# A graph and product-key layer: the feed-forward row normalization moves to ScalarE, the pair lookup is split in two, the attention inverse is made on 16 rows, and the sum of the weights' parts comes after one sort

## The diff under test

ScalarE makes the normalized rows `y` as `x * rstd + shift`, with the shift from VectorE's negated mean and one GpSimd product, placed ahead of its code copies. The 50 pairs are two sets: 20 that may hold any of the 16 places, and 30 that can only hold the last eight. The denominators are summed into 16 rows (one per head), inverted there, and spread to 128 rows by four matmuls with a 0/1 matrix; VectorE then reads them from PSUM. The inverse stands ahead of the one-hots. In the full iterations `apply_weights` and the neighbours' one-hots follow the first of seven sorts, where they preceded all.

```diff
     PAIRS = ((0, 1), (1, 2), (2, 3), (3, 4), (4, 5), (5, 8), (8, 16))
+    EARLY = ((0, 1, 0, 8), (1, 2, 0, 4), (2, 4, 0, 2), (4, 8, 0, 1))
+    LATE = ((0, 1, 8, 16), (1, 2, 4, 8), (2, 3, 2, 5), (3, 4, 2, 4), (4, 5, 1, 3), (5, 8, 1, 2), (8, 16, 0, 1))
+    CE = sum((i1 - i0) * (j1 - j0) for i0, i1, j0, j1 in EARLY)
+    CL = sum((i1 - i0) * (j1 - j0) for i0, i1, j0, j1 in LATE)
...
-        den, projS = dp[:, 0:4 * T].rearrange("p (g t) -> p g t", g=4), dp[0:T, :]
+        projS = dp[0:T, :]
+        den = arena[0:16, 18400:18400 + T]
...
-        Kb = arena[:, 27832:28344].rearrange("p (g c) -> p g c", g=4)
+        Eh = arena[0:16, 27832:28344].rearrange("p (g c) -> p g c", g=4)
+        Kc = arena[:, 18336:18400].rearrange("p (g h) -> p g h", g=4)
...
-        cirep = arena[0:T, 6144:9344].bitcast(I16).rearrange("p (h c r) -> p h c r", h=H, r=TK)
-        found = cirep
+        early = arena[0:T, 6144:7424].bitcast(I16).rearrange("p (h c r) -> p h c r", h=H, r=TK)
+        late = arena[0:T, 7424:8384].bitcast(I16).rearrange("p (h c r) -> p h c r", h=H, r=TK // 2)
...
+            step(nc.gpsimd.memset(Kc[:, :, :], 0.0))
+            for b in range(4):
+                step(nc.gpsimd.memset(Kc[32 * b:32 * b + 32, :, :].rearrange("p g h -> p (g h)")[:, b::20], 1.0))
+            step(nc.gpsimd.tensor_copy(Eh.rearrange("p g (b c) -> p (g b) c", b=4),
+                                       ident[0:16, 0:16].unsqueeze(2).to_broadcast([16, 16, 32])))
...
                 nc.gpsimd.tensor_tensor(x1rstd[:, ds(m, 1)], x1rstd[:, ds(m, 1)], minus_half[0:T, 0:1], ALU.pow)\
                     .then_inc(yrstd_ready, 1)
+                pool.wait_ge(yrstd_ready, m + 1)
+                nc.gpsimd.tensor_tensor(x1mean[:, ds(m, 1)], x1mean[:, ds(m, 1)], x1rstd[:, ds(m, 1)], ALU.mult)\
+                    .then_inc(yshift_ready, 1)
...
-                for i0, i1 in PAIRS:
-                    n, m = ROWS[i0], i1 - i0
-                    o = ci[:, :, OFF[i0]:OFF[i0] + m * n].rearrange("p h (i j) -> p h i j", j=n)
+                at = 0
+                for i0, i1, j0, j1 in EARLY + LATE:
+                    n, m = j1 - j0, i1 - i0
+                    o = ci[:, :, at:at + m * n].rearrange("p h (i j) -> p h i j", j=n)
+                    at += m * n
                     last = nc.gpsimd.tensor_tensor(
                         o, a[:, :, i0:i1].unsqueeze(3).to_broadcast([T, H, m, n]),
-                        b[:, :, 0:n].unsqueeze(2).to_broadcast([T, H, m, n]), ALU.add)
+                        b[:, :, j0:j1].unsqueeze(2).to_broadcast([T, H, m, n]), ALU.add)
...
             def denominators_out(m, bank=7):
                 act.wait_ge(den_ps, m + 1)
-                act.wait_ge(x1_ready, m + 1)
-                nc.scalar.activation(den, ps[:, bank, 0:4 * T].rearrange("p (g t) -> p g t", g=4), ACT.Copy,
+                act.wait_ge(den_spread, m)
+                nc.scalar.activation(den, ps[0:16, bank, 0:T], ACT.Copy,
                                      bias=EPS_DEN).then_inc(den_out, 1)
...
+            def normalize_rows(n):
+                act.wait_ge(yshift_ready, n + 1)
+                act.wait_ge(yT_ps, n)
+                nc.scalar.activation(y, x1[:, n % 3, :], ACT.Identity, scale=x1rstd[:, n:n + 1], bias=x1mean[:, n:n + 1])\
+                    .then_inc(y_ready, 1)
...
-                nc.scalar.activation(cirep[:, a, :, :], ci[:, a, :].unsqueeze(3).to_broadcast([T, 2, C, TK]), ACT.Copy)\
-                    .then_inc(cirep_ready, 1)
+                nc.scalar.activation(early[:, a, :, :], ci[:, a, 0:CE].unsqueeze(3).to_broadcast([T, 2, CE, TK]), ACT.Copy)
+                nc.scalar.activation(late[:, a, :, :], ci[:, a, CE:C].unsqueeze(3).to_broadcast([T, 2, CL, TK // 2]),
+                                     ACT.Copy).then_inc(cirep_ready, 1)
...
                 affine(n, 2)
                 normalize(n, 3)
+                if n2 is not None:
+                    normalize_rows(n2)
                 if p is None and cur is not None:
                     exponentials(cur)
                 if p is not None:
...
-            def attend(m, need, done):
+            def invert(m):
                 dve.wait_ge(den_out, m + 1)
+                nc.vector.reciprocal(den, den).then_inc(inverted, 1)
+
+            def attend(m, bank=7):
+                dve.wait_ge(den_spread, m + 1)
                 dve.wait_ge(q_loaded, m * 16 + 16)
-                k = done(nc.vector.reciprocal(den, den))
-                need(k)
-                nc.vector.tensor_tensor(pin, qm, den, ALU.mult).then_inc(pin_ready, 1)
+                nc.vector.tensor_tensor(pin, qm, ps[:, bank, 0:4 * T].rearrange("p (g t) -> p g t", g=4), ALU.mult)\
+                    .then_inc(pin_ready, 1)
 
             def sum_up(m, need, done):
                 dve.wait_ge(proj_out, m + 2)
@@ -891,7 +923,7 @@
                 k = done(nc.vector.bn_aggr(mv[:, 0, :], bn[:, 0, :]))
...
-                nc.vector.tensor_copy(x1mean[:, ds(m, 1)], mv[:, 0, 0:1]).then_inc(yvar_ready, 1)
+                nc.vector.tensor_scalar(x1mean[:, ds(m, 1)], mv[:, 0, 0:1], -1.0, None, ALU.mult).then_inc(yvar_ready, 1)
...
-            def norm_x1(n, first=False):
-                if not first:
-                    dve.wait_ge(yT_ps, n)
-                dve.wait_ge(yrstd_ready, n + 1)
-                nc.vector.tensor_scalar(y, x1[:, ds(n % 3, 1), :].rearrange("p a d -> p (a d)"), x1mean[:, ds(n, 1)],
-                                        x1rstd[:, ds(n, 1)], ALU.subtract, ALU.mult).then_inc(y_ready, 1)
...
-                    k = done(nc.vector.tensor_tensor(found[:, g, :, :], cirep[:, g, :, :],
-                                                     place[:, g, :].unsqueeze(2).to_broadcast([T, 4, C, TK]),
+                    nc.vector.tensor_tensor(late[:, g, :, :], late[:, g, :, :],
+                                            place[:, g, TK // 2:TK].unsqueeze(2).to_broadcast([T, 4, CL, TK // 2]),
+                                            ALU.bitwise_xor)
+                    k = done(nc.vector.tensor_tensor(early[:, g, :, :], early[:, g, :, :],
+                                                     place[:, g, :].unsqueeze(2).to_broadcast([T, 4, CE, TK]),
                                                      ALU.bitwise_xor))
                 need(k)
-                for w, m in ((25, 25), (12, 12), (6, 6), (3, 3), (1, 1)):
-                    k = done(nc.vector.tensor_tensor(found[:, :, 0:w, :], found[:, :, 0:w, :], found[:, :, w:w + m, :],
+                k = done(nc.vector.tensor_tensor(late[:, :, 0:10, :], late[:, :, 0:10, :], late[:, :, 20:30, :], ALU.min))
+                done(nc.vector.tensor_tensor(early[:, :, 0:10, :], early[:, :, 0:10, :], early[:, :, 10:20, :],
+                                                       ALU.min))
+                need(k)
+                k = done(nc.vector.tensor_tensor(late[:, :, 0:10, :], late[:, :, 0:10, :], late[:, :, 10:20, :], ALU.min))
+                need(k)
+                k = done(nc.vector.tensor_tensor(early[:, :, 0:10, TK // 2:TK], early[:, :, 0:10, TK // 2:TK],
+                                                 late[:, :, 0:10, :], ALU.min))
+                need(k)
+                for w in (5, 2):
+                    k = done(nc.vector.tensor_tensor(early[:, :, 0:w, :], early[:, :, 0:w, :], early[:, :, w:2 * w, :],
                                                      ALU.min))
                     need(k)
-                k = done(nc.vector.tensor_tensor(found[:, :, 0, :], found[:, :, 0, :], found[:, :, 2, :], ALU.min))
-                need(k)
-                k_fi = done(nc.vector.tensor_tensor(fi.rearrange("p (h r) -> p h r", h=H), found[:, :, 0, :],
-                                                    found[:, :, 24, :], ALU.min))
+                k = done(nc.vector.tensor_tensor(early[:, :, 0, :], early[:, :, 0, :], early[:, :, 4, :], ALU.min))
+                need(k)
+                k_fi = done(nc.vector.tensor_tensor(fi.rearrange("p (h r) -> p h r", h=H), early[:, :, 0, :],
+                                                    early[:, :, 1, :], ALU.min))
...
                     sort_scores(n, 0)
                     norms_out(n)
-
+                if ahead is not None:
+                    invert(ahead)
                 dve.wait_ge(wh_ready, i + 1)
...
                 if ahead is not None:
                     add_neighbours(ahead, need, done)
-                    attend(ahead, need, done)
+                    attend(ahead)
...
                 add_neighbours(2, need, done, x1[:, 2, :])
-                attend(0, need, done)
+                invert(0)
+                attend(0, 6)
                 need(done(nc.vector.tensor_copy(iotaL, iotaN[:, 0:LO].unsqueeze(2).to_broadcast([128, LO, 64]))))
                 sum_up(0, need, done)
-                norm_x1(0, True)
+                invert(1)
                 center_weights(3, need, done)
-                attend(1, need, done)
+                attend(1, 5)
```

(44 more changed lines are left out.)

## What the kernel has to compute

```python
xn = layernorm(x)                                  # x: 1250 x 512
h = layernorm(xn) * gamma + beta
mean = segment_sum(h[src], dst) / max(count, 1)    # 21250 edges, dst sorted
gnn = relu(mean @ W_l.T + b_l + h @ W_r.T) + xn
q, k, v = relu(xn @ Wq.T), relu(xn @ Wk.T), xn @ Wv.T       # 16 heads of 32
proj_in = (q @ (v.T k).T) / (q @ sum(k) + 1e-15)   # per head, linear attention
x = x + gnn + proj_in @ W_proj.T + b_proj
y = layernorm(x)                                   # the feed-forward rows
qf = layernorm(y @ Wq_ffn.T + bq) * ln_g + ln_b    # 8 heads of 256, in two halves
s0, s1 = l2norm(qf0) @ l2norm(keys0).T, l2norm(qf1) @ l2norm(keys1).T
sc0, ix0 = top_k(s0, 16); sc1, ix1 = top_k(s1, 16)
cs, ci = sc0[:, None] + sc1[None], ix0[:, None] + ix1[None]
fs, pos = top_k(cs, 16); fi = ci[pos]; w = softmax(fs)
out = x + sum_k w * gelu(y . down[fi]) * up[fi]    # fi is at most 510
```

## Baseline

| | before |
|---|---|
| median of 3 runs | 1040.42 us |
| the profiled execution's own time | 1040.17 us |
| its span | 1038.3 us |
| TensorE busy | 849.0 us (82%) |
| VectorE busy | 805.3 us (78%) |
| ScalarE busy | 313.5 us (30%) |
| GpSimd busy | 416.6 us (40%) |
| chain that ended last | VectorE 36%, TensorE 34%, issue 14%, DMA 6%, GpSimd 5% |
| 605 to 680 us: TensorE, VectorE, ScalarE, GpSimd busy | 66.37, 71.11, 27.03, 37.67 us |
| the same stretch, granted TensorE clock | 0.89 |
| period of the repeating stage (sum of a tile's parts at 650.82 and 725.28 us) | 74.5 us |
| sort of one head (starts 632.47, 636.14, 639.81 us) | 3.67 us |

### One profiled run, no edit

The page is one execution under the profiler, slowest core; times in us unless marked ns, Lnnn a source line. Parts: engine busy times, 40 slices in busy tenths (PEclk is TensorE's granted clock), DMA queues, the critical chain, the costliest instruction groups (busy, mean ns, idle before and its releaser), DMA issues.

```text
span 1038.3 us, 14043 instructions
## 1 busy us (share of the span) xinstructions
PE 849.0 (82%) x3971; PEld 510.7 (49%) x3971; DVE 805.3 (78%) x2688; ACT 313.5 (30%) x635; POOL 416.6 (40%) x491
## 2 busy tenths in 40 slices
PE   2899898999798979789879789889789887692505
PEld 1444555655464645545555555555455455462303
DVE  4796362010779378999999989989989999999992
ACT  1233100001144532432523512612522525244020
POOL 2453354543232564554553554453554522221000
PEclk9999999999999998989889889889889888795656
DMA  9733745656420234324334333243243200000000
GB/s 215 243 129 126 252 138 186 209 175 210 131 92 1 92 95 137 124 84 148 120 84 151 94 112 111 92 122 102 92 121 102 92 1 10 1 11 1 11 0 10
DMA packets 30016, 109.65 MB, mean 106 GB/s; under 512 B 4056, under 2 KB 7500, under 8 KB 28532
## 3 DMA queue, kind: packets, MB, share of 16 engines
q0 software_dynamic: 14400, 70.79, 21.9%
q1 hardware_dynamic: 14494, 37.09, 11.0%
q10 hardware_dynamic: 1046, 0.87, 0.4%
HBM read 94.65 MB, written 14.08 MB: 105 GB/s over the span
## 4 chain that ended last, share of the span: by engine, by line
DVE 36%; PE 34%; issue 14%; DMA 6%; POOL 5%; POOLq 1%; ACT 1%; DVEq 1%; ACTq 0%
PE ps L1177 8%; PE ps L1310 7%; DVE arena L929 5%; DVE side L928 5%; PE ps L1409 4%; DVE side L924 4%; DVE side L933 4%; DVE side L936 3%; DMA arena<-planes,islot 3%; POOL arena L392 3%; PE ps L1208 3%; PE ps L1263 2%; PE ps L1243 2%; DVE GT L1042 2%; DVE arena L989 2%
## 5 line engine op out<-in xcount | busy, mean ns | idle before, releaser
L392 POOL DMA_INDIRECT arena<-planes,islot x180 | 202.0, 1122 | 96.8 <-issue 44.9
L1310 PE MATMUL ps<-wbig,yT 128*125 128x512 f32 x320 | 151.8, 619 | 2.6 <-ACT yT L586 2.6
L1208 PE MATMUL ps<-arena 128*128 128x512 bf16 x540 | 132.6, 384 | 0.0
L1345 PE MATMUL ps<-knT,side 128*125 128x256 f32 x320 | 90.7, 433 | 18.7 <-ACT side L607 18.1
L1310 PEld LDWEIGHTS ps<-wbig,yT 128*125 128x125 f32 x320 | 61.1, 197 | 73.2 <-issue 69.9
L1409 PE MATMUL ps<-arena 128*128 128x32 f16 x630 | 61.9, 286 | 40.8 <-issue 33.0
L1345 PEld LDWEIGHTS ps<-knT,side 128*125 128x125 f32 x320 | 66.8, 215 | 38.5 <-ACT side L607 21.1
L1409 PEld LDWEIGHTS ps<-arena 128*128 128x128 f16 x630 | 61.0, 236 | 46.7 <-issue 38.5
L855 DVE TENSOR_TENSOR arena<-iotaN,ecol 128x768 f16 x30 | 31.1, 1077 | 61.9 <-PE ps L1208 47.1
L617 ACT ACTIVATE arena<-ps 125x512 f32<-125x512 f32 x80 | 46.8, 595 | 98.5 <-PE ps L1345 89.7
L1177 PE MATMUL ps<-wbig,arena 128*125 128x512 f32 x160 | 72.8, 608 | 3.6 <-issue 2.0
(11 more groups left out here) (215 smaller groups left out, 1572.8 us busy)
## 6 DMA issues: line engine op xcount, KB each, us to landing
wbig<-in_w_ffn SPq DMA_DIRECT2D x5, 1024.0 KB, 12.7
wbig<-in_w_first SPq DMA_DIRECT2D x4, 1024.0 KB, 18.6
planes<-arena SPq DMA_DIRECT2D x10, 375.0 KB
arena<-planes,islot POOLq DMA_INDIRECT x180, 4.8
x_kept<-arena SPq DMA_DIRECT2D x10, 250.0 KB
arena<-R_kept SPq DMA_DIRECT2D x10, 250.0 KB
arena<-x_kept SPq DMA_DIRECT2D x10, 250.0 KB
arena<-q_kept SPq DMA_DIRECT2D x10, 250.0 KB, 9.9
```

What stands on the lines that cost most here:

```text
L392: nc.gpsimd.indirect_dma_start(rows[:, u, :], None, planes[:, :], bass.IndirectOffsetOnAxis(ap=islot[:, s, u:u + 1], axis=0)).then_inc(row ...
L1208: last = nc.tensor.matmul(ps[:, 7, :], d_ap, rows[:, u, D * j:D * j + D], start=False, stop=False, skip_group_check=True)
L1310: nc.tensor.matmul(ps[0:T, j % 2, :], yT[:, k, :], WqT[:, j, k, :], start=(k == 0), stop=False)
L1345: last = nc.tensor.matmul(ps[0:T, 3 + h, NK * f:NK * f + NK], vT[:, f, h, :], knT[:, f, :], start=True, stop=True)
```

## Expected

VectorE was taken to set the repeating stage's pace. Savings of 4 us in each of six full stages (24), 4 in the first and 7 in the last three, less 3 for stalls, gave 32 us: 1008 us, 8 in 10 between 993 and 1025.

## On the chip

Change in run time: -4.3%.

| | before | after |
|---|---|---|
| median, 4 runs each | 1040.63 us | 995.87 us (991.32 to 999.6) |
| ratio | | 0.9573, interval 0.9526 to 0.9619 |
| the profiled execution's own time | 1040.17 us | 991.32 us |
| its span | 1038.3 us | 989.5 us |
| period of the repeating stage, mean of six | 74.24 us | 67.97 us |

The kernel is 44.8 us faster. Between the two profiled executions it is 48.8, since the one of after was the fastest of its four: six stages give 37.7 (6 x 6.28), the end of the pipeline 11.5, and the part ahead of the first expert-weight matmuls takes 0.4 back.

A forecast was written before the change was run, and what follows sets the result against it.

The forecast's parts named there:

- VectorE as the limit: In the repeating stage VectorE sets the pace, busy 71.1 of 75 us; TensorE idles 3.46 us before the expert-weight matmuls.
- The sum of VectorE's savings: Per repeating stage VectorE loses 5.8 us: reciprocal 2.4, normalization 1.40, lookup about 2.0.
- The inverse: On VectorE, per stage: the 3.27 us wide reciprocal becomes a 16x125 one of about 0.9, saving 2.4 us.
- counted by elements: VectorE's lookup: xors from 3200 to 2240 elements per half, tree about 6100 to 4300, saving about 2.0 us a stage.
- The sort fills the time of the weight matmuls: On VectorE, one head's sort, 3.67 us, fills the time the weight matmuls run, which the reciprocal filled before.
- The delay through GpSimd: After the row statistics, code copies, gathered rows and TensorE's denominators come some 1.8 us later, hiding about 1.4 us of saving.
- Where the rest falls: Outside the six full stages: 4 us saved in the first stage, 7 in the last three, little in the prologue.
- The way to a slower kernel: Later GpSimd chain and two-step inverse make VectorE wait over 6 us each stage, about 1046 us; chance of slower 0.05.

## Review

### Why the prediction was right, and which of its steps were off

**The main cause.** VectorE sets the pace of the stage that repeats, and the change takes 5.75 us of its 70.73 us busy time per stage, while the one sort moved ahead of the sum of the weights' parts keeps it from waiting for TensorE; the stage goes from 74.24 to 67.97 us. With one part undone at a time the kernel took 1022.0 us (full lookup), 1017.0 (order), 1009.6 (wide inverse) and 1002.8 (normalization on VectorE), against 995.9 with all and 1040.6 with none. Those four losses, 26, 21, 14 and 7, add to 68 us and not to 45: the parts depend on each other.

**VectorE as the limit: right.** The forecast read it from VectorE's 71.1 busy of 75 us and from TensorE's 3.46 us of idle time ahead of the expert weights. With only the wide reciprocal back, the stages grew by 2.3 us, which is the difference of the reciprocals, 2.36. But the margin is thin after the change: TensorE idles at most 0.85 us there.

**The sum of VectorE's savings, 5.8 us a stage: right in size (5.75), wrong in one term.** The inverse (-2.36 measured, 2.4 forecast) and the normalization (-1.40) were as forecast. The lookup was counted by elements, 2.0 us, and gave 0.93. Its first large minimum collides with GpSimd's squares in the full stages, before and after, but by more after: 2.12 us against 0.82 where GpSimd stands idle, and before 2.52 against 1.82. Where no collision falls on it the lookup gives 1.5 us, so the count by elements was too high as well. What came in its place were operations that the change moves but doesn't alter, the neighbours' one-hots with 0.55 us less, as they no longer meet GpSimd's squares, and 0.5 in small ones. That the sum came out within 0.1 us is luck: two misses of about one microsecond cancel.

**The sort fills the time of the weight matmuls: right, and worth 21 us.** With the order put back alone VectorE waited 3.93 us a stage for the 63 matmuls, 23.9 us in six stages, and the kernel took 1017.0 us. After the change these waits are 1.3 us in six stages together.

**The delay through GpSimd: the mechanism was right in the main, its size was wrong.** The forecast had the code copies and gathered rows 1.8 us later (a product of 0.65 us and four additions of 0.28), and took 1.4 us a stage and 3 us more off the saving. The product takes 0.22 us and the four additions 0.49 together, 0.7 us, and nothing was hidden: the stage became 6.28 us shorter, more than VectorE's 5.75. With 1.1 us of additions put in, so that the delay is the forecast's, five of six stages grew by 1.3 us and the sixth, in which the clock fell, by 5.6; the kernel took 1005.0 us. In five stages the added delay so cost about what the forecast's 1.4 us a stage gave for it. VectorE then waited, in the mean of six stages, 0.7 us for the sums of the squares, 0.5 for the expert weights and 0.4 for the code copies, but not for the inverse, where the forecast had one of the waits. This term is most of the miss of 12 us: four us a stage were forecast and 6.3 came, 14 us over six stages between the profiled executions, of which the one of after is 4.6 us below its median.

**Where the rest falls.** The forecast had 4 us in the first stage and 7 in the last three. The first expert-weight matmul starts 0.4 us later, so nothing came there, and the end after the last full stage is 11.5 us shorter (205.0 to 193.5); together 11 either way.

**The way to a slower kernel,** over 6 us of new waits a stage through GpSimd and the two-step inverse, did not come: the spreading matmuls take 1.15 us and VectorE waited for no inverse in the stages.

**The lookup is worth more than its work.** Put back alone it cost 26 us, added alone to the kernel before it gave 23, and VectorE's own operations of it, 0.93 us in each of the six full stages and 1.5 in each of the four other iterations, are 12. The rest was in no term of the forecast. Three things are seen in the traces. First, collisions: in the kernel before, the normalization at 655.22 us falls on GpSimd's squares at 655.33 and takes 1.40 us; with the split alone it ends at 648.48, ahead of the squares at 648.98, and takes 0.55. It was GpSimd's longer chain, which the forecast counted as harm, that put the squares behind it. Hence part of what the forecast gave to moving the normalization is already had from the split, and undoing the move alone cost only 7 us. Second, ScalarE: its code copies for the first half of the heads take 2.4 us with the split and 3.0 without, and TensorE's wait for the queries that ScalarE makes behind them fell from 2.37 us (at 660.28 us) to 1.76 with the split alone. Third, TensorE's clock: with the full lookup in an otherwise unchanged new kernel the granted clock of four of six stages was 0.86 to 0.91, not the 0.92 to 0.95 of the whole change, and eight query passes took up to 5.72 us in place of 3.60, behind waits of 1.1 to 2.3 us for queries and gathered rows. The two stages without this fall were 1.9 us longer than with the whole change, the four with it 4.7. By an estimate from these, 11 of the 22.5 us that six stages lost came with the fall of the clock and 11.5 would be there without it. No run separates these causes.

### What to carry to other kernels

When the engine that sets the pace is sped up, look at what its freed time will wait for, and move an independent piece of work there: here the order was worth 21 us beside a shorter inverse. Take a duration that is far above the same operation's elsewhere (1.40 against 0.55 us) as a sign of a collision, and ask whether the change moves it. With two engines within a microsecond of each other, a small delay in a third one can count for more than itself: 1.1 us on GpSimd lengthened five stages by 1.3 us and one, in which the clock fell, by 5.6.

### What the runs showed of the hardware

- One operation of VectorE on the same shape, a minimum over 125x1280 int16, takes 2.12 us in the six full stages, where GpSimd's squares start close to it (in one of them at 643.21 against 642.81 us), and 0.82 us at 898.63 us, where GpSimd is idle from 894.6 to 906.5. The fp32 normalization of 125x512 takes 1.40 or 0.55 us in the same way. The Trainium skill, page "SBUF — State Buffer", section "SBUF: two separate sides", says that a GpSimd operation, and a VectorE operation in a two-port mode or with two inputs in SBUF (this one against a GpSimd operation that reads SBUF), need the same pair of ports under an exclusive lock: the one that starts first has the pair for its whole instruction, and the other is blocked. The trace agrees in part. The squares keep their 1.03 us (1.02 alone) and only the minimum grows, which looks like blocking and not like sharing; but it grows by 1.3 us, more than the squares last, and by the starts shown the minimum was first, so by that rule the squares should have waited. GpSimd's spans in a profile are rough, so this case can't settle which was first.
- It goes the other way too: with the full lookup put back, GpSimd's gather instructions, 0.95 us each, took 2.07 and 1.43 us beside VectorE's 3200-element xors, which kept their 1.8 us.
- TensorE's granted clock was 0.92 to 0.95 in the stages of the kernel after, whose waits for queries and gathered rows are 1.1 us at most. With the full lookup put back it was 0.86 to 0.91 in four stages, with waits of up to 2.3 us, but 0.93 in a stage with waits of 2.33, 1.12 and 1.18, so the length of a wait alone doesn't tell whether the clock falls. At the lower of its two levels, 1.2 GHz, work takes up to twice as long: the score matmuls took 3.68 us behind a wait of 2.34 us and 1.99 behind one of 1.10.
- A reciprocal of 128x500 takes 3.27 us and of 16x125 0.92 us; the difference over 375 elements of a row is about 6.3 ns each, an estimate. Making the same value once per head, and spreading it with matmuls of 1.15 us on TensorE, was worth 14 us.
